# Routing, experts and last normalisation as one unrolled program, with three turns of the shared expert after the experts

**Profile.** How to read it: one execution, slowest core, us unless ns; L and a number is a source line. 1 busy time by engine, 2 the same in 40 slices (tenths; PEclk the granted TensorE clock), 3 DMA queues, 4 the chain that set the end, 5 groups by cost and what they waited for, 6 DMA issues and landing times. The chain is left out here.

```text
span 2928.3 us, 42488 instructions
## 1 busy us (share of the span) xinstructions
PE 2760.2 (94%) x12784; PEld 2279.8 (78%) x12784; DVE 2219.8 (76%) x3403; ACT 1332.7 (46%) x2262; POOL 707.6 (24%) x630
## 2 busy tenths in 40 slices
PE   8999999999999999999999999999979888879990
PEld 6888888888888888888888888888857767668880
DVE  5888888888888888888888888888886666623334
ACT  4555555555555545555555555555431111124443
POOL 2121222221122122122211111111102242446650
PEclk9999999999999999999999999999988888879995
DMA  3111111031111112111111111101024121147876
GB/s 112 37 37 36 35 37 36 29 98 38 32 36 32 36 36 86 43 36 32 36 39 32 57 61 32 32 29 32 18 77 159 44 87 43 44 144 229 252 182 238
DMA packets 217216, 199.92 MB, mean 68 GB/s; under 512 B 18684, under 2 KB 166220, under 8 KB 217152
## 3 DMA queue, kind: packets, MB, share of 16 engines
q1 hardware_dynamic: 198592, 179.50, 19.4%
q0 software_dynamic: 14336, 11.23, 2.2%
q10 hardware_dynamic: 4224, 8.39, 0.8%
HBM read 164.75 MB, written 44.21 MB: 71 GB/s over the span
## 5 line engine op out<-in xcount | busy, mean ns | idle before, releaser
L540 PE MATMUL p_g<-xt,w_sb 128*128 (+1 forms) x4608 | 1108.6, 390 | 10.1 <-DVE xt L505 10.0
L540 PEld LDWEIGHTS p_g<-xt,w_sb 128*128 128x128 f32 x4608 | 866.5, 188 | 190.5 <-DVE xt L505 10.5
L359 ACT ACTIVATE y_even<-p_s,neg_max 128x1024 f32<-128x1024 f32 x512 | 572.6, 1118 | 941.6 <-DVE neg_max L415 941.5
L415 DVE TENSOR_REDUCE neg_max<-p_s 128x1 f32<-128x1024 f32 x512 | 625.9, 1222 | 289.9 <-PE p_s L555 287.6
L555 PE MATMUL p_s<-qk 128*128 128x512 f32 x3072 | 779.7, 389 | 7.3 <-ACT y_even L359 7.3
L555 PEld LDWEIGHTS p_s<-qk 128*128 128x128 f32 x3072 | 576.2, 188 | 129.2 <-ACT y_even L359 6.5
L430 DVE SCALAR_TENSOR_TENSOR colsum<-y_even,inv,colsum 128x1024 f32<-128x1024 f32 x448 | 579.7, 1294 | 18.5
L265 POOL TENSOR_TENSOR w_sb<-w_raw,w_sb 128x512 fp32r<-128x512 f32 x192 | 257.3, 1340 | 1268.9 <-ACT w_sb L313 1268.9
L578 PE MATMUL p_o<-wo_sb,val 128*128 128x512 f32 x1536 | 374.2, 393 | 3.8 <-DVE val L458 3.2
L578 PEld LDWEIGHTS p_o<-wo_sb,val 128*128 128x128 f32 x1536 | 287.6, 189 | 70.7 <-issue 5.5
L1242 PE MATMUL p_f<-xT,s_sb 128*128 128x512 f32 x768 | 203.5, 419 | 38.1 <-issue 30.0
(11 more groups left out here) (146 smaller groups left out, 2256.3 us busy)
## 6 DMA issues: line engine op xcount, KB each, us to landing
w_raw<-in_w_qkv SPq DMA_DIRECT2D x192, 256.0 KB, 2.8
wo_raw<-in_w_o SPq DMA_DIRECT2D x64, 256.0 KB, 2.8
y_sb<-in_x SPq DMA_DIRECT2D x32, 256.0 KB, 3.7
y_rows<-y_sb SPq DMA_DIRECT2D x32, 256.0 KB, 2.1
raw<-in_w_gate SPq DMA_DIRECT2D x16, 512.0 KB
raw<-in_w_up SPq DMA_DIRECT2D x16, 512.0 KB
raw<-in_w_down SPq DMA_DIRECT2D x16, 512.0 KB
acc_rows<-ab SPq DMA_DIRECT2D x8, 1024.0 KB
```

Of the source, the lines that this page charges most:

```text
L359: act.activation(ex[:, t % 2], p_s[:, t % 2], ACT.Exp, bias=neg_max[:, t % 2], accum_out=rowsum[:, t % 2]).then_inc(act_e, 1)
L415: dve.tensor_reduce(neg_max[:, t % 2], p_s[:, t % 2], AX_X, ALU.max, negate=True)\
L540: ins = pe.matmul(p_g[:, g % 2], w_sb[:, a, r, c], xt_part(batch_par, b, c, half * NB, NB), start=(c == 0 and (a, b) == PASSES[0]), stop=( ...
```

**Timings so far.**

| what | value |
|---|---|
| time, median of 3 runs | 2923.81 us (2922.59 to 2928.61) |
| the profiled execution, time / span | 2930.06 / 2928.3 us |
| PE, PEld, DVE busy | 94%, 78%, 76% of the span |
| ACT, POOL busy | 46%, 24% of the span |
| mean granted TensorE clock | 0.967 of full speed |

**Computes.**

```python
x = layernorm(x + attention(x))
scores = sigmoid(x @ router_w.T)              # 32 experts in 8 groups
topk_idx = top 4 of the best 3 groups by scores + e_bias
topk_w = 2.5 * scores[topk_idx] / sum(scores[topk_idx])
Xp = x[slots_token]                           # gather, 160 tokens an expert
Y = (silu(Xp @ W_gate) * (Xp @ W_up)) @ W_down
out = zeros.at[slots_token].add(Y * slots_w)  # scatter-add
shared = (silu(x @ shared_gate.T) * (x @ shared_up.T)) @ shared_down.T
return layernorm(x + out + shared)
```

**Modification.** The three programs become one without loops. Turns of 512 tokens are still routed in order 0 to 7, but the shared expert runs for turns 0, 2, 4, 6 and 7 (EARLY) in that stage, so that two turns are routed within one turn of the shared expert. For turns 1, 3, 5 (LATE) the rows of x go to `acc` alone; they are loaded, transposed and split again, and their shared expert runs after the 32 experts, its result added to the rows of `acc` in SBUF, between the pieces of the last normalisation. Routing of these turns reads an unsplit transpose. Writing the first normalisation's rows moves from DVE (`norm1.write`) to ACT (`write_x`), and x + shared is built in the buffer of x2. The shared weights are loaded by chunks, and the low part of the down weights is made on POOL. SBUF tiles are overlaid on each other. The core of the diff, new lines only:

```diff
+    norm1.routing = (y, router_wT, e_bias, (gate_T, up_T, down_T), x2, table)
+def experts(nc, ready, weights, x2, acc, C_SLOTS):
+    KEPT[-1].experts = (weights, C_SLOTS)
+def last_norm(nc, acc, out):
+    norm1 = KEPT.pop()
+    with norm1.stack:
+        after_attention(nc, norm1, acc, out)
+def after_attention(nc, norm1, acc, out):
...
+    EARLY = (0, 2, 4, 6, 7)
+    LATE = (1, 3, 5)
+    PARTS_OF = {0: 0, 2: 1, 4: 0, 6: 1, 7: 0, 1: 0, 3: 1, 5: 0}
+    X2_OF = {0: (0, 0), 2: (1, 0), 4: (0, 1), 6: (1, 1), 1: (2, 0), 3: (2, 1), 5: (2, 2), 7: (2, 3)}
...
+        y_buf = [norm1.y[0][:], as_rows(arena[:, 0])]
+        x2_buf = [norm1.x2[0][:], as_rows(arena[:, 1]), as_rows(arena[:, 4])]
...
+        TURN_ORDER = tuple((c, False) for c in range(TURNS)) + tuple((c, True) for c in LATE)
+        SHARE_ORDER = EARLY + LATE
+        OUT_ORDER = (0, 2, 1, 4, 6, 3, 7, 5)
+        OUT_BUF = {0: 0, 2: 1, 1: 2, 4: 3, 6: 4, 3: 5, 7: 0, 5: 1}
+        OUT_USE = {c: 0 if c not in (7, 5) else 1 for c in range(TURNS)}
...
+            def load_y(c):
+                on_sp.wait_ge(act_ln, TT * (c - 2))
+                sp.dma_start(y_buf[c % 2], rows_of(y, c)).then_inc(in_y[c % 2], 16)
+            def store_x(c):
+                q, k = X2_OF[c]
+                if c > 0:
+                    on_sp.wait_ge(act_ln, TT * c)
+                sp.dma_start(rows_of(x2, c), x2_buf[q]).then_inc(out_x[q], 16)
+                if c in LATE:
+                    sp.dma_start(rows_of(acc, c), x2_buf[q]).then_inc(out_a[q], 16)
+            def store_a(c):
+                q, k = X2_OF[c]
+                on_sp.wait_ge(dve_a, TT * (share(c) + 1))
+                sp.dma_start(rows_of(acc, c), x2_buf[q]).then_inc(out_a[q], 16)
...
+            for u in EARLY[0:3]:
+                store_x(u + 2)
+                if u + 4 < TURNS:
+                    load_y(u + 4)
+                store_x(u + 3)
+                if u + 5 < TURNS:
+                    load_y(u + 5)
+                store_a(u)
+            store_a(6)
+            sp.wait_ge(out_a[1], 32)
+            sp.wait_ge(out_x[1], 32)
+            sp.wait_ge(pe_r, 6)
+            load_expert(2)
+            load_expert(3)
+            for q in range(3):
+                sp.wait_ge(out_x[q], 16 * (4 if q == 2 else 2))
+            for q in range(2):
+                sp.wait_ge(out_t[q], 16 * TT * TOPK * (TURNS // 2))
+            sp.dma_start(slots[:], table.rearrange("(p n) w -> p n w", p=HALF)).then_inc(in_t, 16)
+            store_a(7)
+            for e in range(RING, E):
+                load_expert(e)
...
+            load_late(1)
+            load_late(3)
+            for h in range(2):
+                sp.wait_ge(out_ey[h], 16 * E)
+            sp.wait_ge(pe_ef, 2 * E)
+            sp.wait_ge(act_wd, E)
+            sp.wait_ge(dve_wd, E)
+            load_o(0)
+            load_late(5)
+            for c in (2, 1, 4, 6, 3):
+                load_o(c)
+            store_o(0)
+            store_o(2)
+            load_o(7)
+            load_o(5)
+            for c in (1, 4, 6, 3, 7):
+                store_o(c)
+            store_o(5, range(0, 2))
+            store_o(5, range(2, 4))
+            for q in range(len(out_rows)):
+                sp.wait_ge(out_o[q], {0: 32, 1: 48}.get(q, 16))
...
+            def write_x(c):
+                q, k = X2_OF[c]
+                on_act.wait_ge(dve_st, c)
+                on_act.wait_ge(out_x[q], 16 * k)
+                on_act.wait_ge(out_a[q], 16 * k)
+                if q == 2:
+                    on_act.wait_ge(pe_t, TT * (c - 1))
+                for j in range(TT):
+                    act.activation(x2_buf[q][:, j], y_buf[c % 2][:, j], ACT.Identity,
+                                   bias=n_shift[:, c % 2, j:j + 1], scale=n_scale[:, c % 2, j:j + 1])\
+                        .then_inc(act_ln, 1)
...
+                if e == E - 2:
+                    hi_t(1, 0, True)
+                    hi_t(1, 1, True)
+                weigh_e(e, 0)
+                weigh_e(e, 1)
+                if e + 1 < E:
+                    hi_h(e + 1)
+                if e == E - 2:
+                    hi_t(1, 2, True)
+                    hi_t(1, 3, True)
+            hidden(5, 0)
+            hidden(5, 1)
+            hi_t(3, 0, True)
+            hi_t(3, 1, True)
+            write_o(0)
+            hidden(5, 2)
+            hi_t(3, 2, True)
+            hi_t(3, 3, True)
+            hidden(5, 3)
+            write_o(2)
...
+            def stats(rows, tiles, scale, shift):
+                for j in tiles:
+                    link.then(dve.bn_stats(bn[:, j], rows[:, j]))
+                link.settle_idle(spare[:])
+                for j in tiles:
+                    link.then(dve.bn_aggr(mv[:, j], bn[:, j]))
+                link.settle()
+                at = slice(tiles[0], tiles[-1] + 1)
+                ln_rsqrt(dve, link, norm1.EPS, mv[:, at, 1], small[:, 0, at], scale, small[:, 2, at])
+                return stt(out=shift, in0=mv[:, at, 0], scalar=-1.0, in1=scale, op0=ALU.mult, op1=ALU.mult)
+            def norm(c):
+                on_dve.wait_ge(in_y[c % 2], 16 * (c // 2 + 1))
+                on_dve.wait_ge(act_ln, TT * (c - 2))
+                stats(y_buf[c % 2], range(TT), n_scale[:, c % 2], n_shift[:, c % 2]).then_inc(dve_st, 1)
+            def norm_o(c, tiles=range(TT)):
+                q = OUT_BUF[c]
+                on_dve.wait_ge(in_o[q], 16 * (OUT_USE[c] + 1))
+                if c in LATE:
+                    on_dve.wait_ge(dve_a, TT * share(c) + tiles[-1] + 1)
+                at = slice(tiles[0], tiles[-1] + 1)
+                stats(out_rows[q], tiles, o_scale[:, c, at], o_shift[:, c, at]).then_inc(dve_o, 1)
...
+            for n, u in enumerate(EARLY[0:3]):
+                choose_groups(u)
+                times(n, 0)
+                if u > 0:
+                    place(u - 1)
+                lo_hidden(n, 0)
+                choose_experts(u)
+                times(n, 1)
+                weigh(u)
+                lo_hidden(n, 1)
+                norm(u + 2)
+                times(n, 2)
+                place(u)
+                lo_hidden(n, 2)
+                lo_t(u + 2, 0)
+                lo_t(u + 2, 1)
+                choose_groups(u + 1)
+                times(n, 3)
+                lo_t(u + 2, 2)
+                lo_hidden(n, 3)
+                lo_t(u + 2, 3)
+                choose_experts(u + 1)
+                weigh(u + 1)
+                norm(u + 3)
+                add_shared(u, 0)
+                add_shared(u, 1)
+                add_logits(u + 2)
+                add_shared(u, 2)
+                add_shared(u, 3)
...
+            def share_step(n, f):
+                times(n, f)
+                lo_hidden(n, f)
+            share_step(5, 0)
+            norm_o(0)
+            share_step(5, 1)
+            lo_t(3, 0, True)
+            lo_t(3, 1, True)
+            share_step(5, 2)
+            lo_t(3, 2, True)
+            lo_t(3, 3, True)
+            share_step(5, 3)
+            norm_o(2)
+            for j in range(TT):
+                add_shared(1, j)
...
+            share_step(7, 2)
+            share_step(7, 3)
+            add_shared(5, 0)
+            add_shared(5, 1)
+            norm_o(5, range(0, 2))
+            add_shared(5, 2)
+            add_shared(5, 3)
+            norm_o(5, range(2, 4))
...
+            def gate_up(n, f):
+                u = SHARE_ORDER[n]
+                on_pe.wait_ge(dve_t, TT * (n + 1))
+                if n == 0:
+                    on_pe.wait_ge(dve_s, 2 + f)
+                if f >= 2:
+                    on_pe.wait_ge(dve_f, IC * n + f - 1)
+                elif n == len(EARLY):
+                    on_pe.wait_ge(dve_ef, E - 1 + f)
                 else:
+                    on_pe.wait_ge(dve_a, TT * (n - 1) + 2 * f + 2)
                 for r in range(2):
                     for k in range(KC):
                         for a, b in PASSES:
+                            ins = pe.matmul(p_f[:, f % 2, r], s_sb[:, a, r, k, cols(f)], parts[:, PARTS_OF[u], b, k],
+                                            start=(k == 0 and (a, b) == PASSES[0]),
                                             stop=(k == KC - 1 and (a, b) == PASSES[-1]))
                 ins.then_inc(pe_f, 1)
...
+            for n, u in enumerate(EARLY[0:3]):
+                gate_up(n, 0)
+                if u > 0:
+                    count(u - 1)
+                turn(u + 1, 0)
+                turn(u + 1, 1)
+                gate_up(n, 1)
+                turn(u + 1, 2)
+                turn(u + 1, 3)
+                gate_up(n, 2)
+                logits(u + 1)
+                if u == 0:
+                    pe.wait_ge(pool_c, 9)
+                count(u)
+                turn(u + 2, 0)
+                turn(u + 2, 1)
+                gate_up(n, 3)
+                turn(u + 2, 2)
+                turn(u + 2, 3)
+                down_first(n)
+                logits(u + 2)
```

(331 more changed lines are left out.)

792 lines of the change are left out of this document (292 added, 500 removed).

**Forecast.** TensorE was taken to bound the kernel in two stages and idle in the seams. First stage and seam 142 us less, tail 53 less, late turns 130 more: 65 us less, 2859 us, 8 times in 10 between 2815 and 2898.

**After the run.** The kernel needs nearly the same time, 0.31% less.

The changed kernel takes 2919.04 us (median of 15 runs, 2910.97 to 2926.35); the kernel before took 2929.14 us beside it. The ratio is 0.9969 with a 95% interval of 0.9957 to 0.9981: about 10 us faster, where 65 us were forecast. The profiled execution has a span of 2917.4 us; 2928.3 us before.

A forecast was written before the change was run, and what follows sets the result against it.

The forecast's parts named there:

- The first stage falls from 384 to 262 us: First stage, routing plus shared expert: 3 x 58 + 48 + 40 = 262 us instead of 384.
- VectorE's waits in a turn of the kernel before hang on the shared expert's matmuls: First stage before the change: DVE waits on the shared expert's matmuls, 38 us of them in front of one line.
- TensorE bounds the turns of the kernel before: First stage before the change: a turn takes 48 us; PE is busy 43 of 50 us, DVE 33.
- VectorE has 49 us of work in a pair, and with waits it takes 58 us: Pair of routed turns with one shared turn: DVE 49 us, PE about 50 us, with waits 58 us.
- The seam of 20 us goes: Between first stage and experts: the last shared turn covers the table's writing and reading, so 20 us go.
- three late turns and a wait cost 130 us: Behind the experts: three turns of about 40 us plus 10 us of DVE waiting for last scatter-adds, 130 us more.
- the tail falls from 67 to about 14 us: Behind the last matmul, where PE idled during normalisation: 67 us falls to about 14, 53 us less.
- The strongest way to be slower: First stage: DVE waits 18 us per routed turn, pair 85 us; stage and seam lose 61; near 2940 us; slower 0.06.

**Why the prediction was wrong.**

The direction was right and the size was not: 65 us less were forecast, with a range of 2815 to 2898 us, and 10 us came. Point by point:

- *The first stage falls from 384 to 262 us, three pairs of routed turns at 58 us.* This step failed. It took 313.2 us. The step left out GpSimd's bursts of table writes, 16 indirect DMAs for each routed turn, near the end of which TensorE, VectorE and ScalarE start little or nothing, for 12 us in the longest hold-up. The 58 us are what a pair takes once the bursts are cut to one write (57.8 and 58.1 us); with the bursts the second and third pair took 68 and 74 us. Of the 51 us missed, 38 us are the bursts (313.2 us against 275.4 us with one write of 16) and 13 us other terms that came out too small: the first pair, in which VectorE also splits the shared weights, took 66 us without the bursts instead of 58, and turns 6 and 7 together 94 us instead of 88.
- *VectorE's waits in a turn of the kernel before hang on the shared expert's matmuls.* This is the misreading under it. The 38 us of waits in front of one line stood beside ScalarE's name, but with 15 of 16 table writes left out they were 0.8 us. They were hold-ups by the bursts, one to each routed turn. So they were counted as going away with a shared turn, where a pair still has two bursts.
- *TensorE bounds the turns of the kernel before.* Right only without the bursts: then it is busy 238.1 of 238.1 us at 39.7 us a turn, and of the 49.1 us measured between the same marks 9 are the burst's.
- *VectorE has 49 us of work in a pair, and with waits it takes 58 us.* Without the bursts the sum is right, by some luck: VectorE had 45 us of work and 13 us of waits, not 49 and 9. That its work is on the path is shown by adding to it: 10 us more work on VectorE in a pair made it 9.5 us longer. With the bursts 35 us more in the whole stage cost 6 us.
- *The seam of 20 us goes; three late turns and a wait cost 130 us; the tail falls from 67 to about 14 us.* 18.8 us went, 132.8 us were added, and the tail is 9.8 us.
- *The strongest way to be slower: waits stay with each routed turn, and a pair takes 85 us.* The mechanism was the right one, its size too large: 68 to 74 us.

The main cause of the measured outcome: a turn of the shared expert costs 44 us behind the experts (132.8 / 3, waits included) but its removal frees only 23 us in the first stage (70.4 / 3), as the routing it leaves behind still takes its place on VectorE and its burst still holds up the engines. That loses 62 us; seam and tail give back 76 us; the experts cost 4 us more; about 10 us remain.

Part of even the 70.4 us is burst: with one write of 16 in both kernels the three turns free only 39.9 us (315.3 to 275.4 us). Holding up cost 68 us in the kernel before (383.6 us against 315.3 us with one write) and 38 us after, since there part of it falls into waits that are there anyway. That last reason is argued from the two stages, not tried by itself. With the bursts away the change loses: 2848.7 us for the kernel before and 2872.4 us for the changed one, both with one write of 16 and one run each; with every write done but at most four in flight, 2878.5 us before and 2905.3 us after.

**What to carry to other kernels.**

Before work is moved off a stage, find out to what each wait in it belongs: a gap that appears on several engines at once with no reason in the profile belongs to none of them, so look at which stream of transfers runs beside it, and cut that stream to see. A stage bound by TensorE with one unit of work per turn may be bound by VectorE's order with half of it, so that removing matmuls frees far less than they cost elsewhere. A long run of small indirect DMAs is cheap to test with a wait after every few.

**What the runs showed of the hardware.**

- A burst of 16 indirect DMAs from GpSimd of 128 eight-byte entries each, one every 1.27 us with no wait between, holds up TensorE, VectorE and ScalarE. In the kernel before this lasts from 14 to 17 us after the burst's start until 1 or 2 us behind its end; in the changed kernel it differed from burst to burst: 12 us in one that began 1.4 us behind another, some 3 us in one that began 17.5 us behind. TensorE then starts an instruction only every 0.7 or 1.4 us, while the DMA engines are busy for 2% of the time (2380 to 2387 us of the changed kernel). With a wait after every four none of this can be seen, in either kernel (39.5 instead of 49.1 us a turn in the kernel before). In the experts' stage, indirect DMAs of 80 rows, issued with waits between them, left TensorE busy for 250.9 of 257.6 us. What in the chip does it is open; so is the number of writes in flight, or their rate, at which it begins, beyond that four at a time held up nothing here. Every run on record has its span and clock recorded, so a part of the recording itself in the hold-up is not excluded.
- In the routing turns the loops cost TensorE nothing that can be seen. The Trainium skill (Runtime: NRT & Kernel Launch, "Instruction fetch mechanics") says that a taken branch can stall an engine while the instructions at its target are fetched, and that this is one reason to prefer unrolled kernels. Here six turns of the kernel before, four of them in its loop, ran with TensorE busy 238.1 of 238.1 us once the bursts were cut, so no such stall reached TensorE.
